# A graph layer's head: maxima across partitions by the PE and VectorE, the first two h transposed on the PE, first coefficients on VectorE, loads in a new order

**Profiler page.** The page is one execution under the profiler, slowest core; times in us unless marked ns, Lnnn a source line. Parts: engine busy times, 40 slices in busy tenths (PEclk is TensorE's granted clock), DMA queues, the critical chain, the costliest instruction groups (busy, mean ns, idle before and its releaser), DMA issues.

```text
span 416.5 us, 9387 instructions
## 1 busy us (share of the span) xinstructions
PE 352.3 (85%) x3068; PEld 212.9 (51%) x3068; DVE 286.4 (69%) x649; ACT 276.0 (66%) x584; POOL 186.7 (45%) x372
## 2 busy tenths in 40 slices
PE   3703826129999999999999999999999999979986
PEld 3301422006575656565656565656565656556654
DVE  1663463136788787878787878787878787677484
ACT  2270762076969696968686868686868686853833
POOL 2412321378282828282828282828282828270000
PEclk9965995759999999999999999999999999989999
DMA  7985045004474847474747474747474744453234
GB/s 250 242 211 143 2 96 134 0 0 78 126 186 118 188 117 185 116 186 116 186 115 187 115 187 114 187 114 188 113 189 112 190 114 113 113 116 76 77 77 151
DMA packets 88422, 55.42 MB, mean 133 GB/s; under 512 B 51874, under 2 KB 88356, under 8 KB 88404
## 3 DMA queue, kind: packets, MB, share of 16 engines
q1 hardware_dynamic: 87696, 54.21, 51.2%
q10 hardware_dynamic: 644, 0.79, 0.6%
q0 software_dynamic: 64, 0.20, 0.2%
HBM read 17.44 MB, written 12.58 MB: 72 GB/s over the span
## 4 chain that ended last, share of the span: by engine, by line
PE 37%; issue 17%; DVE 16%; ACT 15%; DMA 6%; SPq 3%; POOL 2%; DVEq 2%; ACTq 1%; POOLq 0%
PE bank L945 10%; PE bank L947 10%; PE bank L946 10%; ACT h_parts L436 5%; DVE stats L590 4%; ACT bank L563 4%; DMA x_all<-in_x_dram 4%; ACT h_tok L436 3%; PE bank L1124 3%; PE bank L1129 3%; DVE masks L839 2%; DMA hT<-h_parts 2%; DVE g_parts L701 2%; ACT hg_hi L462 2%; DVE bank L849 1%
## 5 line engine op out<-in xcount | busy, mean ns | idle before, releaser
L945 PE MATMUL bank<-gw_hi,hT 128*128 128x385 f16 (+2 forms) x204 | 65.6, 326 | 39.1 <-DMA hT<-h_parts 19.3
L393 POOL TENSOR_TENSOR h_parts<-h_tok,h_parts 128x1536 f16<-128x1536 f32 x14 | 43.4, 3101 | 105.9 <-ACT h_parts L436 105.9
L945 PE MATMUL bank<-hT,m_hi 128*128 128x512 f16 x144 | 55.7, 387 | 10.9 <-DMA hT<-h_parts 9.7
L946 PE MATMUL bank<-gw_lo,hT 128*128 128x385 f16 (+2 forms) x204 | 64.8, 322 | 0.0
L947 PE MATMUL bank<-gw_hi,hT 128*128 128x385 f16 (+2 forms) x204 | 64.8, 322 | 0.0
L945 PE MATMUL bank<-wo_hi,z_hi 128*128 128x384 f16 x180 | 58.7, 326 | 0.0
L946 PE MATMUL bank<-wo_lo,z_hi 128*128 128x384 f16 x180 | 58.7, 326 | 0.0
L947 PE MATMUL bank<-wo_hi,z_lo 128*128 128x384 f16 x180 | 58.7, 326 | 0.0
L436 ACT ACTIVATE h_tok<-x_all,ln_add,ln_mul 128x384 f32 (+1 forms) x64 | 45.0, 703 | 18.8 <-POOL ln_add L321 18.4
L946 PE MATMUL bank<-hT,m_hi 128*128 128x512 f16 x144 | 55.6, 386 | 0.0
L947 PE MATMUL bank<-hT,m_lo 128*128 128x512 f16 x144 | 55.6, 386 | 0.0
(11 more groups left out here) (121 smaller groups left out, 708.1 us busy)
## 6 DMA issues: line engine op xcount, KB each, us to landing
x_all<-in_x_dram SPq DMA_DIRECT2D x16, 768.0 KB, 6.2
out_dram<-x_all SPq DMA_DIRECT2D x15, 768.0 KB, 4.5
hg_parts<-hg_lo SPq DMA_DIRECT2D x32, 192.0 KB, 3.5
hg_parts<-hg_hi SPq DMA_DIRECT2D x32, 192.0 KB, 3.8
out_dram<-x_all SPq DMA_DIRECT2D x4, 192.0 KB, 1.9
x_all<-in_L_gnn_W_w_dram SPq DMA_DIRECT2D x1, 576.0 KB, 5.2
x_all<-in_L_gnn_W_w_dram ACTq DMA_DIRECT2D x1, 576.0 KB, 5.7
gcn_raw<-in_L_gnn_gcn_w_dram SPq DMA_DIRECT2D x1, 576.0 KB, 10.7
```

Of the source, the lines that this page charges most:

```text
L393: nc.gpsimd.tensor_tensor(h_parts[:, :, 1, :], h_tok[:, :, :], h_parts[:, :, 0, :], ALU.subtract).then_inc(h_split, 1)
L945: nc.tensor.matmul(dst, lh, rh, start=(c == 0), stop=False)
L946: nc.tensor.matmul(dst, lh, rl, start=False, stop=False)
```

**Timings so far.**

| what | before |
|---|---|
| time, median of 3 runs | 415.49 us (414.45 to 417.85) |
| the profiled execution: its time / its span | 418.62 us / 416.5 us |
| PE / DVE / ACT / POOL busy, share of the span | 85% / 69% / 66% / 45% |
| PE busy in the stretches 20 to 30 and 80 to 90 us | 0.00 us and 0.00 us |
| PE busy in 0 to 10 us (18 rows) and 10 to 20 us (23 rows) | 3.90 us and 7.74 us |
| PE busy in 100 to 110 and 110 to 120 us | 10.00 us and 10.00 us |

**Reference program.**

```python
h = max(layernorm(x), 0)                          # x: 128 graphs, 64 nodes, 384 features
hi = h @ W1[:384] + emb[adj] @ W1[384:] + b1      # per pair i, j
hj = h @ W2[:384] + emb[adj] @ W2[384:] + b2
A = softmax(where(adj != 0, sum(hi * hj), -1e9))  # over j, 64 x 64 per graph
x + relu((A @ h) @ gcn_w + gcn_b) @ Wo + bo
```

**Patch.**

- The four maxima across partitions (gcn_w, M, Wo, the largest type) leave POOL. A PE transpose turns the column of 128 partial maxima into a row in PSUM, DVE reduces the row, and a product with a row of ones gives the value to all partitions; the type flag stays on one partition.
- h of tiles 0 and 1 is made in f32 only (4 ACT instructions for a tile, not 8), transposed by 12 PE transposes into banks 3 to 5, and split there into high parts by ACT and low parts by DVE, straight into `hT`. The DMA transpose remains for tiles 2 and on.
- The layer norm's coefficients of tile 0 are computed on DVE in 20 instructions, the inverse root by an integer seed and four Newton steps. Those of tile 1 and on stay on POOL.
- The vectors u and v and the constant come from small PE products, and v rides along as a 385th column of the M product; 7 dot products leave DVE.
- Tile 1 of x is loaded ahead of the first half of `adj`; of the largest type, DVE takes the second half in place of two ACT passes; `bias_all` is made in two halves; Wo's largest magnitude is taken later.

```diff
-                sp.wait_ge(h_split, s + 1)
-                if s >= 2:
-                    sp.wait_ge(s_done, s - 1)
+                sp.wait_ge(h_split, s - 1)
+                sp.wait_ge(s_done, s - 1)
                 sp.dma_start_transpose(hT[half][:, :, :], h_parts[:, :, :, :].rearrange("p k n d -> p (k n d)"))\
                   .then_inc(hT_landed, 16)
...
             sp.wait_ge(x_loaded, 16)
+            load_x(1)
             sp.dma_start(adj_all[:, 0:HALF, :], adj_rows[:, 0:HALF, :]).then_inc(adj_loaded, 16)
-            load_x(1)
             sp.dma_start(adj_all[:, HALF:, :], adj_rows[:, HALF:, :]).then_inc(adj_rest_loaded, 16)
             sp.dma_start(wo_raw[:, :, :], Wo.rearrange("(c p) e -> p c e", p=P)).then_inc(wo_loaded, 16)
             for s in range(2, 4):
                 sp.wait_ge(x_loaded, 16 * s)
                 load_x(s)
...
-            pool.wait_ge(weight_peaks, 1)
-            nc.gpsimd.partition_all_reduce(peak_all[:, DC + 2:DC + 3], peak_part[:, DC + 2:DC + 3], P,
-                                           ABSMAX).then_inc(weight_peaks_all, 1)
-            pool.wait_ge(m_peaks, DC + 1)
-            nc.gpsimd.partition_all_reduce(peak_all[:, 0:DC + 1], peak_part[:, 0:DC + 1], P,
-                                           ABSMAX).then_inc(m_peaks_all, 1)
             main_coefficients(1)
-            pool.wait_ge(top_types, QUARTERS)
-            nc.gpsimd.partition_all_reduce(top_all[:, :], top_type[:, :], P, MAX).then_inc(top_types_all, 1)
-            nc.gpsimd.tensor_scalar(bias_all[:, :, :], adj_all[:, :, :], -float(EDGE), HIDDEN,
-                                    ALU.add, ALU.mult).then_inc(bias_made, 1)
+            for n in range(2):
+                pool.wait_ge((top_types, top_read)[n], (QUARTERS // 2, 1)[n])
+                half = slice(n * HALF, (n + 1) * HALF)
+                nc.gpsimd.tensor_scalar(bias_all[:, half, :], adj_all[:, half, :], -float(EDGE), HIDDEN,
+                                        ALU.add, ALU.mult).then_inc(bias_made, 1)
...
+            def early_normalise(s):
+                act.wait_ge(coef_ready, COEF_STEPS * (s + 1))
+                if s:
+                    act.wait_ge(early_t, s)
+                for k in range(KT):
+                    nc.scalar.activation(h_tok[:, k, :], x_all[:, s, k, :], ACT.Relu, bias=ln_add[:, k:k + 1],
+                                         scale=ln_mul[:, k:k + 1]).then_inc(h_ready, 2)
+            def early_high_parts(s):
+                act.wait_ge(early_t, s + 1)
+                for c in range(DC):
+                    nc.scalar.activation(hT_parts[s][:, :, 0, c, :], early_bank[c], ACT.Copy).then_inc(early_high, 1)
...
-            for c in range(DC):
-                if c == DC - 1:
-                    normalise(0)
-                act.wait_ge(m_done, c + 1)
-                nc.scalar.activation(m_raw[:, c, :], bank[c][:, 0:D], ACT.Copy).then_inc(m_copied, 1)
+            def m_copy(d):
+                act.wait_ge(m_done, d + 1)
+                nc.scalar.activation(m_raw[:, d, :], bank[d][:, 0:D + 1], ACT.Copy).then_inc(m_copied, 1)
+            m_copy(0)
+            early_normalise(0)
+            m_copy(1)
             act.wait_ge(weight_scales_ready, 1)
             for c in range(DC):
                 nc.scalar.activation(gw_hi[:, c, 0:D], gcn_raw[:, c, 0:D], ACT.Copy,
                                      scale=scale[:, SC_GCN:SC_GCN + 1]).then_inc(gw_high, 1)
+            early_high_parts(0)
+            m_copy(2)
             types_excess(0)
...
+            for k in range(1, KT):
+                hg_high_part(0, k)
             nc.scalar.activation(gw_hi[:, :, D], pair_vec[:, 1, :], ACT.Copy,
                                  scale=scale[:, SC_M:SC_M + 1]).then_inc(gw_high, 1)
-            for k in range(1, KT):
-                hg_high_part(0, k)
-            types_excess(2)
-            g_high_part(0, 0)
-            g_whole(0)
-            types_excess(3)
-            for c in (1, 2):
+            early_normalise(1)
+            for c in range(DC):
                 g_high_part(0, c)
...
-            def token_low(s):
-                dve.wait_ge(h_ready, 2 * KT * (s + 1))
-                nc.vector.tensor_tensor(h_parts[:, :, 1, :], h_tok[:, :, :], h_parts[:, :, 0, :],
-                                        ALU.subtract).then_inc(h_split, 1)
+            def early_low_parts(s):
+                for c in range(DC):
+                    dve.wait_ge(early_high, DC * s + c + 1)
+                    nc.vector.tensor_tensor(hT_parts[s][:, :, 1, c, :], early_bank[c], hT_parts[s][:, :, 0, c, :],
+                                            ALU.subtract).then_inc(early_low, 1)
+            def first_coefficients():
+                mean_e, mean_o, m2_e, m2_o = (stats6[:, :, n] for n in (1, 4, 2, 5))
+                gap, total, var, root, sq = (first[n] for n in ("gap", "sum", "var", "root", "sq"))
+                dve.wait_ge(stats_ready, 1)
+                nc.vector.tensor_tensor(gap, mean_e, mean_o, ALU.subtract).then_inc(coef_step, 1)
+                nc.vector.tensor_tensor(total, mean_e, mean_o, ALU.add).then_inc(coef_step, 1)
+                nc.vector.tensor_tensor(var, m2_e, m2_o, ALU.add).then_inc(coef_step, 1)
+                dve.wait_ge(coef_step, 1)
+                nc.vector.scalar_tensor_tensor(sq, gap, D / 4, gap, ALU.mult, ALU.mult).then_inc(coef_step, 1)
+                dve.wait_ge(coef_step, 4)
+                nc.vector.scalar_tensor_tensor(var, sq, D * EPS, var, ALU.add, ALU.add).then_inc(coef_step, 1)
+                dve.wait_ge(coef_step, 5)
+                nc.vector.tensor_scalar(root.bitcast(i32), var.bitcast(i32), -0.5, ROOT_SEED,
+                                        ALU.mult, ALU.add).then_inc(coef_step, 1)
+                for n in range(4):
+                    dve.wait_ge(coef_step, 6 + 3 * n)
+                    nc.vector.scalar_tensor_tensor(sq, root, -0.5, root, ALU.mult, ALU.mult).then_inc(coef_step, 1)
+                    dve.wait_ge(coef_step, 7 + 3 * n)
+                    nc.vector.tensor_tensor(sq, sq, var, ALU.mult).then_inc(coef_step, 1)
+                    dve.wait_ge(coef_step, 8 + 3 * n)
+                    nc.vector.scalar_tensor_tensor(root, sq, 1.5, root, ALU.add, ALU.mult).then_inc(coef_step, 1)
+                dve.wait_ge(coef_step, 18)
+                nc.vector.tensor_scalar(ln_mul, root, H_SCALE * D ** 0.5, None, ALU.mult).then_inc(coef_step, 1)
+                dve.wait_ge(coef_step, 19)
+                nc.vector.scalar_tensor_tensor(ln_add, total, -0.5, ln_mul, ALU.mult, ALU.mult)\
+                  .then_inc(coef_ready, COEF_STEPS)
+            def row_top(col, row, row_made, counted):
+                dve.wait_ge(row_made, 1)
+                nc.vector.tensor_reduce(peak_one[0:1, col:col + 1], row, AX.X, ALU.max).then_inc(counted, 1)
...
-                nc.vector.tensor_copy(w2T[:, c, :], bank[3 + c][:, 0:D]).then_inc(w_copied, 1)
+                nc.vector.tensor_copy(w2T[:, c, 0:D], bank[3 + c][:, 0:D]).then_inc(w_copied, 1)
+            dve.wait_ge(pq_projected, 1)
+            nc.vector.tensor_copy(w2T[:, :, D], bank[6][:, 0:DC]).then_inc(q_copied, 1)
+            nc.vector.tensor_copy(p_col[:, :], bank[6][:, DC:2 * DC]).then_inc(q_copied, 1)
+            dve.wait_ge(q_copied, 2)
+            nc.vector.tensor_tensor(pq_part[:, :], w2T[:, :, D], p_col[:, :], ALU.mult).then_inc(q_copied, 1)
             statistics(0)
-            dve.wait_ge(e_loaded, 16)
...
-            def dot(out_col, rows, vector):
-                if dots_made[0]:
-                    dve.wait_ge(dot_done, dots_made[0])
-                nc.vector.tensor_tensor_reduce(out=product[:, :], in0=rows, in1=vector, scale=1.0, scalar=0.0,
-                                               op0=ALU.mult, op1=ALU.add, accum_out=out_col).then_inc(dot_done, 1)
-                dots_made[0] += 1
-            dots_made = [0]
-            dve.wait_ge(pq_projected, 1)
-            nc.vector.tensor_copy(q_row[:, :], bank[7][:, 0:D]).then_inc(q_copied, 1)
-            for d in range(DC):
-                dot(pair_vec[:, 0, d:d + 1], w2_raw[:, d, :], bank[6][:, 0:D])
+            dve.wait_ge(pairs_done, 1)
+            nc.vector.tensor_copy(pair_vec[:, 0, :], bank[7][:, PAIRS]).then_inc(pairs_copied, 1)
...
+            dve.wait_ge(gcn_wide, 1)
+            nc.vector.tensor_scalar(peak[:, SC_GCN:SC_GCN + 1], bank[6][:, WIDE:WIDE + 1], TINY, None,
                                     ALU.max).then_inc(scale_step, 1)
...
-            for c in range(1, DC):
-                dve.wait_ge(m_copied, c + 1)
...
-            dve.wait_ge(m_peaks_all, 1)
-            nc.vector.tensor_reduce(peak[:, SC_M:SC_M + 1], peak_all[:, 0:DC + 1], AX.X, ALU.max)\
-              .then_inc(scale_step, 1)
-            dve.wait_ge(scale_step, 6)
-            nc.vector.tensor_scalar(peak[:, SC_M:SC_M + 1], peak[:, SC_M:SC_M + 1], TINY, None,
+            early_low_parts(0)
```

(180 more changed lines are left out.)

48 lines of the change are left out of this document (18 added, 30 removed).

**After the run.** New time over old: 0.939, so faster.

| kernel | median us | ratio to the kernel before on the same chip, 95% interval |
|---|---|---|
| before | 416.67 | |
| after | 392.69 (391.71 to 394.0) | 0.939 (0.9352 to 0.9427) |

The two medians divide to 0.942, inside the interval of the ratio; the gain is 24 us by the medians and 25 us by the ratio.

What follows compares the result with a forecast made beforehand. The head bounds the start of the loop: hg of tile 1 moves from 91.6 to near 66 us through two chains, about 25 us less, 23.5 counted, giving 392 us, with 386 to 401 holding it 8 times in 10.

Steps and rivals of the forecast that it cites:

- two chains: Before the loop: h of tile 0, and the coefficients of tile 2 on POOL, lead to hg of tile 1.
- The loop keeps its time, and the start of hg of tile 1 sets the end: Loop untouched, PE busy from 100 us; hg of tile 1 moves from 91.6 to near 66, about 25 us less.
- The way to a slower kernel: Denser head lowers PE's clock in the loop: 5% of about 300 us, 421 us; slower by over 1%: chance 0.01.
- with Wo's reduction gone: On POOL, tile 2's coefficients wait for statistics near 52 us and end near 59, not 84.8.
- The delay was put down to the reduction: On POOL, Wo's reduction was said to hold the coefficients of tile 2 until 78.4 us.
- h of tile 0: whole near 20 us, hg near 28: In the head, without four f16 passes: h whole near 20 us, hg starts near 28, about 10 us earlier.
- Twelve PE transposes of h cost 2.7 us: On PE ahead of hg of tile 0: about 2.7 us, 0.22 each, from 18 in 3.90 us.
- The steps between them and hg: Behind the transposes of tile 0: splitting and the gcn scale take about 6 us.
- The coefficients of tile 0 on DVE bring 2 us: In the head, coefficients on VectorE come some 2 us earlier, helping h be whole near 20 us.
- Tile 1 ready near 50 us, statistics near 52: Tile 1, transposed by PE without a second DMA wait, ready near 50 us; tile 2's statistics near 52.
- the 1.5 us that the forecast had set aside: Of about 25 us gained before hg of tile 1, 23.5 counted; semaphore hops and half-clock PE restarts eat some.

**Why the prediction was right.**

It forecast 392 us, and 392.69 was measured. Its mechanism held in the main (two chains lead to the start of hg of tile 1, and that point sets the time), but some of its terms were off, and they partly cancel, so being 0.7 us away is closer than the working was. The main cause of the gain is that POOL no longer changes between reductions and arithmetic. With all four reductions put back on POOL, and everything else of the change kept, the kernel took 415.61 us, against 418.69 us of the kernel before on the same chip: 22 of the 25 us by which the whole change is faster (ratios 0.9918 and 0.939) are gone again. With Wo's reduction alone put back, 9 us were gone. Each change between the two kinds of instruction leaves POOL idle for 6 to 8 us.

Step by step:

- **The loop keeps its time, and the start of hg of tile 1 sets the end.** This held: 91.58 to 67.08 us is 24.5, the span fell by 24.3, and the granted clock of the loop is 0.99 in both. The way to a slower kernel that the forecast named, a lower clock in the loop after a denser head, didn't happen.
- **POOL: with Wo's reduction gone, which held them until 78.4 us, the coefficients of tile 2 wait for statistics near 52 us and end near 59.** In the kernel after they end at 60.25. But Wo's reduction alone doesn't bring that: with only Wo's maximum moved to the PE, in the kernel before, they ended at 70.65 us, because the type reduction and its gaps still stood ahead, and the time fell by 13 us. The forecast named none of the other three reductions. They were worth 13 us more (402.19 us with only Wo's back on POOL, 415.61 with all four), and its 59 us came out because the change moves them too.
- **The delay was put down to the reduction; what costs is the change of kind.** With all four reductions left on POOL, but Wo's placed beside the type reduction so that two changes fell away, the kernel took 405.45 us, 12.6 us less than before. By the Trainium skill (GPSIMD Engine Reference, 2.1 Instruction dispatch), the first call to a freshly loaded kernel of the engine pays about 6 us of code load with no visible instruction. The gaps here, 5.9 to 8.2 us and mostly marked as issue, agree in size at their low end, and they appear in both directions and each time anew; that they are such loads is not shown by any run. The Trainium skill (GPSIMD Engine Reference, 4.1 Engine selection) sends a reduction along partitions to GpSimd. In this kernel the measurement decides otherwise, since a reduction marked with 0.4 us brought up to 14 us of gaps, and a PE transpose, a DVE reduction and a PE product did the same beside other work.
- **h of tile 0: whole near 20 us, hg near 28, 10 us earlier than before.** h was whole at 20.55, but hg started at 30.69 (37.95 before), 7.3 us earlier. The term that was missed is PE's own queue, 3.7 us. PE came to the transposes of h at 24.3 us, behind the pair products and the second column group of M. The 24 rows of pair products lie between the first and the second group of M and lasted 4.9 us (15.58 to 20.49), and before them the first group started at 12.55 and not 10.79, because its 385th column needs the small weights. Part of this was at a lower clock. Three stretches of the kernel after (from:to and length in us, then busy us and instruction counts of PE, its weight loads, DVE, ACT and POOL, then granted clock, DMA share, GB/s)

```profile
12.00:16.00 4.00, 3.45 (x10) 2.17 (x10) 3.67 (x18) 0.39 (x1) 0.00 (x0) 0.72 0.93 301
15.60:20.50 4.90, 4.90 (x24) 4.90 (x25) 3.20 (x13) 2.94 (x5) 0.00 (x0) 0.50 0.98 297
20.40:24.20 3.80, 3.80 (x8) 1.94 (x8) 0.69 (x3) 0.15 (x1) 0.00 (x0) 0.53 1.02 311
```

  show PE busy throughout from 15.6 us, at 0.50 to 0.53, that is at 1.2 GHz nearly to the end, where the kernel before had 1.00 from 10 to 20 us. How much of the lateness is the clock's stays open: in the kernel after with only Wo's reduction back on POOL, the pair products took 2.19 and 0.81 us at 1.00, and hg of tile 0 still started at 30.86 us, because the first column group had started 1.4 us later there (13.93) and taken 4.19 us and not 3.03.
- **Twelve PE transposes of h cost 2.7 us.** They took 1.5 (24.27 to 25.74 us). The estimate came from the transposes of the weights, 0.22 us each; these ran at 0.12. Both are recorded at a granted clock of 1.00, and what makes the difference is open. The steps between them and hg took 4.9 us, and the forecast had about 6.
- **The coefficients of tile 0 on DVE bring 2 us.** They ended at 17.96 us (19.38 before), but PE was not there yet. With them put back on POOL the kernel took 394.38 us, a ratio of 0.9427 (0.9368 to 0.9486) beside 0.939 (0.9352 to 0.9427): no gain that can be told from none.
- **Tile 1 ready near 50 us, statistics near 52.** Ready at 51.9, statistics end at 53.7. With the DMA transposes of both tiles put back, the kernel took 400.08 us, 7 us (5 to 9) more than the kernel after by the ratios. So the PE transposes are worth 7 us, but only once POOL is out of the way: with the reductions on POOL they and all else were worth 3.

So on tile 0 terms were off in opposite directions: 3.7 us in PE's queue, for which the forecast had nothing, against 2.3 us that the transposes and the steps behind them took less. hg of tile 0 came 2.7 us later than forecast. What was left of the lateness, a little over 1 us at the coefficients and at hg of tile 1 (67.08, forecast 66), is within the 1.5 us that the forecast had set aside.

**What to carry to other kernels.**

Look at an engine's gaps ahead of and behind an instruction, not only at its duration: a reduction of 0.4 us on GpSimd cost up to 14 us, because it stood between arithmetic instructions. If such a reduction must stay there, put it beside another one: that single move was worth 12.6 us in the kernel before, half of what the whole change brought. And a wait that is large in total (29.1 us behind DMA transposes) may be nearly free, as long as another engine's chain ends later; its worth shows only when that chain is gone.

**What the runs showed of the hardware.**

- GpSimd had 5.9 to 8.2 us of unnamed idle time at each change between a partition reduction and elementwise arithmetic, in either direction (five in one kernel: 7.51, 5.91, 6.95, 5.90, 7.07 us; the longest, 8.22 us, behind M's reduction with only Wo's maximum on the PE). Between two neighbouring reductions there was none (52.02 and 52.33 us). Where the engine waits longer for its data anyway, the gap is hidden: Wo's reduction put back into the kernel after started 0.1 us after its data, with 10.47 us of idle time ahead of it.
- Products with a single moving column cost as much as their weight load: 18 rows in 3.63 us, 0.20 each, at a granted clock of 0.50 (1.2 GHz). The same 18 took 2.19 us, 0.12 each, at 1.00 in the kernel after with Wo's reduction back on POOL. The kernel before, with wide products in the same stretch, kept 1.00 (columns as in the stretches further up):

```profile
10.00:20.00 10.00, 7.74 (x23) 4.01 (x22) 6.64 (x16) 1.56 (x3) 4.87 (x20) 1.00 0.93 245
```

  In the kernel after, the clock fell near 13.7 us, while PE worked on the first column group of M and before these narrow products began (15.58), so they are not what lowered it. What did was not tested.
- The recorded clock doesn't always tell the pace of PE. In the kernel after with Wo's reduction back on POOL, six products of 385 columns took 4.19 us for the first column group of M and 2.21 us for the third, and the granted clock is recorded as 1.00 in both stretches:

```profile
13.93 4.19 PE L1040 MATMUL bank<-x_all 128*128 128x385 f32 x6 [0.56 <-issue]
17.91 2.19 PE L1047 MATMUL bank<-p_col,x_all 128*128 128x1 f32 x18
...
26.16 2.21 PE L1040 MATMUL bank<-x_all 128*128 128x385 f32 x6
```

  Why is open.
